# Gathering some groups of layer 3 ahead of its attention sum, 25 row blocks instead of 26 in two stages, and layer 3's weights loaded in layer 2

### Which function is being tuned?

```python
# layer 0
transformed = einsum('ni,rio->rno', x, weight)           # 16 relations
x = norm(x + segment_sum(transformed[type, src] * edge_weight, dst))
# layer 2: messages from relu([h[src], h[dst], attr] @ eW1 + eb1) @ eW2 + eb2, summed by dst, and an update
# layer 3, 4 heads of 64
h = x @ W
e = leaky_relu(a_src[src] + a_dst[dst])                  # a_src, a_dst: h times att_src, att_dst, by head
e_exp = exp(e - segment_max(e, dst)[dst])
out = segment_sum(h[src] * e_exp / denom[dst], dst)      # with self loops
x = norm(x + unit(relu(out + bias)))
```

### Which lines change?

Four of the 14 laps (7, 9, 11, 13) get their rows another way in the six later trips of the attention sum. While the logits run, GpSimd fills laps 0 to 6 with the first seven groups; through laps 7 to 13 it then gathers those 24 later groups (96 indirect DMAs), and stores each as one plain block of 512 KB in memory. After that it fills laps 7 to 13 with their first groups. In the attention sum SP loads each stored group back with one plain DMA when its lap comes free, and GpSimd gathers only the other ten of every 14. VectorE waits on the load instead of the gather for these groups.

The relation rows of layer 0 and the message tables of layer 2 are made for 25 row blocks, not 26. Layer 3's weight matrix and attention vectors are loaded, and their product columns computed, in the middle of layer 2's node stage, into a buffer that stays for the whole kernel; other stages use the same buffer for small tables of theirs.

```diff
+EARLY = (7, 9, 11, 13)
...
+            with sp.Fori(0, HW - 1) as it:
                 for h in range(2):
-
-                    sp.wait_ge(paired, PAIRS * (2 * it + h) + PAIRS)
-                    sp.dma_start(x_t[:, h, :, :],
-                                 ins["x_t"].rearrange("(c k) n -> k c n", c=KC)[:, :, bass.ds((2 * it + h) * P, P)]
-                                 ).then_inc(x_in[h], 16)
+                    load_window(it, h)
+            load_window(HW - 1, 0)
...
-            with pe.Fori(0, HW) as it:
+            def transform_window(it, h):
+                pe.wait_ge(x_in[h], 16 * it + 16)
...
+                    transform_window(it, h)
+            transform_window(HW - 1, 0)
-            pe.wait_ge(out_dve, (NW + 1) * (PAIRS // 2))
+            pe.wait_ge(out_dve, (NL + 1) * (PAIRS // 2))
...
-def layer2_nodes(nc, st, weights):
+def layer2_nodes(nc, st, ins, weights):
...
+        att_in = sem("att_in")
...
+        @block.sync
+        def _(sp):
+            sp.dma_start(st.gat_w[:, :, 0:D], ins["L3_W"].rearrange("(c k) f -> k c f", k=P)).then_inc(att_in, 16)
+            sp.dma_start(st.gat_att[:, 0, :], ins["L3_att_src"].rearrange("h c -> (h c)").partition_broadcast(P)).then_inc(att_in, 16)
+            sp.dma_start(st.gat_att[:, 1, :], ins["L3_att_dst"].rearrange("h c -> (h c)").partition_broadcast(P)).then_inc(att_in, 16)
...
+            def attention_columns():
+
+                dve.wait_ge(att_in, 48)
+                for k in range(KC):
+                    last = dve.tensor_tensor(product_w[:, k, :, :], st.gat_w[:, k, 0:D].unsqueeze(1).broadcast_to([P, 2, D]),
+                                             st.gat_att[:], ALU.mult)
+                link(last)
+                for k in range(KC):
+                    last = dve.tensor_reduce(st.gat_w[:, k, D:D + 2 * HEADS],
+                                             product_w[:, k, :, :].rearrange("p s (a c) -> p (s a) c", c=CH), AX.X, ALU.add)
+                link(last)
+
             for p in range(PAIRS):
+                if p == PAIRS // 2:
+                    attention_columns()
...
-            dve.wait_ge(loaded, 48)
-            for k in range(KC):
-                dve.tensor_tensor(product_w[:, k, :, :], w[:, k, 0:D].unsqueeze(1).broadcast_to([P, 2, D]), att[:], ALU.mult
-                                  ).then_inc(chain, 1)
-            for k in range(KC):
-                dve.wait_ge(chain, k + 1)
-                dve.tensor_reduce(w[:, k, D:D + 2 * HEADS], product_w[:, k, :, :].rearrange("p s (a c) -> p (s a) c", c=CH),
-                                  AX.X, ALU.add).then_inc(w_set, 1)
...
+        back = [sem(f"back{u}") for u in range(LAPS)]
+        early_out = [sem(f"early_out{u}") for u in range(LAPS)]
+        OWN, SPARE = LAPS // 2, LAPS - LAPS // 2
+        early = [LAPS * it + u for it in range(1, TRIPS) for u in EARLY]
+        passes = [len(range(lap - OWN, len(early), SPARE)) if lap >= OWN else 0 for lap in range(LAPS)]
...
+            for lap in EARLY:
+                sp.sem_inc(back[lap], 16)
...
             sp.wait_ge(turned_out, 2 * TURNS)
             sp.dma_start(arena[:, 0:NL * D].rearrange("p (w f) -> p w f", w=NL), st.gat_rows.rearrange("(w p) f -> p w f", p=P)
                          ).then_inc(own_in, 16)
+            for lap in range(OWN, LAPS):
+                sp.wait_ge(early_out[lap], 16 * passes[lap])
+            for n, g in enumerate(early):
+                sp.wait_ge(folded, g - LAPS + 3)
+                sp.dma_start(rings[g % LAPS].rearrange("p k f -> p (k f)"), st.early_rows[n, :, :]).then_inc(back[g % LAPS], 16)
...
-            for t in range(NT):
-                g = t // GROUP
-                if g >= LAPS and t % GROUP == 0:
+            def gather_group(g, lap):
+                for k in range(GROUP):
+                    pool.indirect_dma_start(rings[lap][:, k, :], None, st.gat_rows,
+                                            bass.IndirectOffsetOnAxis(ap=st.src[:, GROUP * g + k:GROUP * g + k + 1], axis=0)
+                                            ).then_inc(arrived[lap], 16)
+
+            def put_away(n):
+
+                lap = OWN + n % SPARE
+                pool.wait_ge(arrived[lap], 16 * GROUP * (n // SPARE + 1))
+                pool.dma_start(st.early_rows[n, :, :], rings[lap].rearrange("p k f -> p (k f)")).then_inc(early_out[lap], 16)
+
+            for g in range(OWN):
+                gather_group(g, g)
+            for n, g in enumerate(early):
+                lap = OWN + n % SPARE
+                if n >= SPARE:
+                    pool.wait_ge(early_out[lap], 16 * (n // SPARE))
+                gather_group(g, lap)
+                if n >= 2:
+                    put_away(n - 2)
+            put_away(len(early) - 2)
+            put_away(len(early) - 1)
+            for g in range(OWN, NG):
+                if g in early:
+                    continue
+                if g < LAPS:
+                    pool.wait_ge(early_out[g], 16 * passes[g])
+                else:
                     pool.wait_ge(folded, g - LAPS + 3)
-                pool.indirect_dma_start(rings[g % LAPS][:, t % GROUP, :], None, st.gat_rows,
-                                        bass.IndirectOffsetOnAxis(ap=st.src[:, t:t + 1], axis=0)
-                                        ).then_inc(arrived[g % LAPS], 16)
+                gather_group(g, g % LAPS)
...
-                dve.wait_ge(arrived[lap], 16 * GROUP * (TRIP // LAPS * it + u // LAPS) + 16 * GROUP)
+                if lap in EARLY:
+                    dve.wait_ge(arrived[lap], 16 * GROUP * (passes[lap] + 1))
+                    dve.wait_ge(back[lap], 16 * it + 16)
+                else:
+                    dve.wait_ge(arrived[lap], 16 * GROUP * it + 16 * GROUP * (passes[lap] + 1))
...
+        st.early_rows = nc.dram_tensor("attention_early_table", [len(EARLY) * (TRIPS - 1), P, GROUP * D], F32, kind="Internal").ap()
...
-        st.src_rows = rows("message_src_table", HID2)
+        st.src_rows = nc.dram_tensor("message_src_table", [NL * P, HID2], F32, kind="Internal").ap()
...
-        st.rel_rows = nc.dram_tensor("relation_table", [NP * RELS, D], F32, kind="Internal").ap()
+        st.rel_rows = nc.dram_tensor("relation_table", [NL * P * RELS, D], F32, kind="Internal").ap()
+        columns = D // P * (D + 2 * HEADS)
+        st.gat = sb("gat", [P, columns + 2 * D])
+        st.gat_w = st.gat[:, 0:columns].rearrange("p (k f) -> p k f", k=D // P)
+        st.gat_att = st.gat[:, columns:columns + 2 * D].rearrange("p (s f) -> p s f", s=2)
```

More of the change, by code:

```diff
@@ L71 @@
 SLOPE = 0.2
-assert NG % TRIP == 0 and TRIP % LAPS == 0 and TRIP % 2 == 0 and EP % (CHUNKS * P) == 0 and N <= NL * P
+assert NG % TRIP == 0 and TRIP == LAPS and TRIP % 2 == 0 and EP % (CHUNKS * P) == 0 and N <= NL * P
 assert TURN * FINE * 2 == 2 * P and BODY % TURN == 0 and 0 < REST < TURN // 2 and REST % 2 == 0 and FINE * 2 * NG >= N and COUNTS <= 512
@@ L367, in transform_by_relation @@
         has_few = sb("has_few", [1, NG], I32)
-        split = sb("split", [P, 2, NT], I32)
+        split = st.gat[:, 0:2 * NT].bitcast(I32).rearrange("p (h t) -> p h t", h=2)
         highs_in, plan_set, plan_out, plan_in, moved = (sem(n) for n in ("highs_in", "plan_set", "plan_out", "plan_in", "moved"))
@@ L380, in _, with load_window @@
                 sp.dma_start(to[:], ins[name]).then_inc(rows_in, 16)
-            with sp.Fori(0, HW) as it:
+            def load_window(it, h):
+                sp.wait_ge(paired, PAIRS * (2 * it + h) + PAIRS)
+                sp.dma_start(x_t[:, h, :, :],
+                             ins["x_t"].rearrange("(c k) n -> k c n", c=KC)[:, :, bass.ds((2 * it + h) * P, P)]
+                             ).then_inc(x_in[h], 16)
+            with sp.Fori(0, HW - 1) as it:
                 for h in range(2):
-                    sp.wait_ge(paired, PAIRS * (2 * it + h) + PAIRS)
-                    sp.dma_start(x_t[:, h, :, :],
-                                 ins["x_t"].rearrange("(c k) n -> k c n", c=KC)[:, :, bass.ds((2 * it + h) * P, P)]
-                                 ).then_inc(x_in[h], 16)
+                    load_window(it, h)
+            load_window(HW - 1, 0)
             sp.dma_start(st.x[:].rearrange("p (w f) -> p w f", w=NW),
@@ L399, in _ @@
             pe.sem_inc(paired, 2 * PAIRS)
-            with pe.Fori(0, HW) as it:
-                for h in range(2):
[L402 to L406, removed]
-                        for k in range(KC):
-                            last = pe.matmul(banks[b][:], x_t[:, h, k, :], st.rel_weights[:, b, :, k, :],
-                                             start=(k == 0), stop=(k == KC - 1))
-                        last.then_inc(paired, 1)
+            def transform_window(it, h):
+                pe.wait_ge(x_in[h], 16 * it + 16)
+                for b in range(PAIRS):
+                    pe.wait_ge(st.rel_loaded[b], 16)
```

(141 more changed lines are left out.)

### What did one profiled run look like?

The page is one execution under the profiler, slowest core; times in us unless marked ns, Lnnn a source line. Parts: engine busy times, 40 slices in busy tenths (PEclk is TensorE's granted clock), DMA queues, the critical chain, the costliest instruction groups (busy, mean ns, idle before and its releaser), DMA issues. The chain is left out here.

```text
span 3238.8 us, 53034 instructions
## 1 busy us (share of the span) xinstructions
PE 2527.4 (78%) x11615; PEld 1232.2 (38%) x11675; DVE 1764.9 (54%) x4817; ACT 958.3 (30%) x2100; POOL 1257.4 (39%) x1243
## 2 busy tenths in 40 slices
PE   5999966767659999998699999989958945644440
PEld 2444422222226666653233333358842212322220
DVE  3444476777764232221288888844446766644447
ACT  1222145555542110002255555533210002111114
POOL 0000067777740000001267777721108005777770
PEclk9999967777769999999899999999989975555555
DMA  4444534444442222323588888820027533333331
GB/s 142 165 165 165 208 122 136 144 140 144 133 133 72 72 82 82 102 72 121 194 261 263 263 263 264 264 77 1 1 58 214 134 82 104 92 100 99 99 98 41
DMA packets 190209, 434.69 MB, mean 134 GB/s; under 512 B 50620, under 2 KB 90563, under 8 KB 186580
## 3 DMA queue, kind: packets, MB, share of 16 engines
q0 software_dynamic: 69056, 205.60, 21.4%
q1 hardware_dynamic: 109748, 163.93, 15.8%
q10 hardware_dynamic: 11104, 61.94, 4.7%
HBM read 332.09 MB, written 99.25 MB: 133 GB/s over the span
## 5 line engine op out<-in xcount | busy, mean ns | idle before, releaser
L1641 POOL DMA_INDIRECT l2e_from_src<-message_src_table,src x392 | 378.9, 967 | 275.1 <-POOLq L1637 104.0
L730 POOL DMA_INDIRECT l_ring<-relation_table,src_type x392 | 393.8, 1005 | 127.1 <-issue 80.0
L1815 PE MATMUL l2e_edge_sum<-l2e_w_mix,l2e_mix 128*128 128x512 f32 x776 | 360.7, 608 | 27.1 <-DVE l2e_mix L1680 25.8
L408 PE MATMUL rel_pair<-rel_weights,rel_x_t 128*128 128x512 f32 x832 | 360.0, 596 | 21.7 <-DMA rel_x_t<-in_x_t 21.7
L2598 POOL DMA_INDIRECT l3a_near_ring<-attention_table,src x196 | 212.3, 1083 | 304.6 <-PE l3a_bank L2758 181.7
L1650 ACT ACTIVATE l2e_hidden<-l2e_hidden 128x512 f32<-128x512 f32 x392 | 242.3, 630 | 251.6 <-DVE l2e_hidden L1721 249.4
L1721 DVE TENSOR_TENSOR l2e_hidden<-l2e_edge_sum,l2e_from_src 128x512 f32<-128x512 f32 x392 | 256.3, 687 | 9.7 <-PE l2e_edge_sum L1815 3.5
L408 PEld LDWEIGHTS rel_pair<-rel_weights,rel_x_t 128*128 128x128 f32 x832 | 159.0, 191 | 221.9 <-issue 221.9
L1815 PEld LDWEIGHTS l2e_edge_sum<-l2e_w_mix,l2e_mix 128*128 128x128 f32 x776 | 140.3, 190 | 248.6 <-issue 155.2
L1512 POOL MEMSET acc<- 128x13312 f32 x1 | 11.2, 11192 | 528.0 <-POOLq L1030 528.0
L2598 POOL DMA_INDIRECT acc<-attention_table,src x168 | 188.3, 1121 | 51.2 <-issue 51.2
(11 more groups left out here) (438 smaller groups left out, 4267.8 us busy)
## 6 DMA issues: line engine op xcount, KB each, us to landing
relation_table<-acc ACTq DMA_DIRECT2D x26, 2048.0 KB, 6.5
l_few_counts<-adjacency_table SPq DMA_DIRECT2D x50, 416.0 KB, 3.2
adjacency_table<-l_counts SPq DMA_DIRECT2D x25, 800.0 KB
l_few_counts<-adjacency_table SPq DMA_DIRECT2D x50, 384.0 KB, 3.8
l3a_row_bytes<-edge_byte_table SPq DMA_DIRECT2D x98, 192.0 KB, 3.4
l2e_dst_all<-dst_by_group_table SPq DMA_DIRECT2D x98, 128.0 KB
l2e_mix<-in_edge_attr_t SPq DMA_DIRECT2D x98, 128.0 KB
l2e_w_mix<-message_dst_table SPq DMA_DIRECT2D x98, 128.0 KB
```

The lines of the kernel that those rows point to most:

```text
L408: last = pe.matmul(banks[b][:], x_t[:, h, k, :], st.rel_weights[:, b, :, k, :], start=(k == 0), stop=(k == KC - 1))
L730: pool.indirect_dma_start(ring[:, t % RING, :], None, st.rel_rows, bass.IndirectOffsetOnAxis(ap=st.src_type[:, t:t + 1], axis=0)).then_inc ...
L1641: pool.indirect_dma_start(from_src[:, k, :], None, st.src_rows, bass.IndirectOffsetOnAxis(ap=st.src[:, t:t + 1], axis=0)).then_inc(src_in[ ...
L1815: pe.matmul(edge_sum[k][:], mix[:, h, k * P:(k + 1) * P], w_mix[:, h, :], start=True, stop=True).then_inc(attr_summed, 1)
```

### How long did it take before?

| | |
|---|---|
| time, median of 3 | 3248.55 us |
| profiled execution | 3240.28 us, span 3238.8 us |
| PE busy | 2527.4 us (78%) |
| DVE busy | 1764.9 us (54%) |
| GpSimd (POOL) busy | 1257.4 us (39%) |
| DMA | 434.69 MB, mean 134 GB/s |

### What happened to the run time?

Change in run time: -2.9%.

The changed kernel takes 3149.36 us (median of 4 runs, 3148.15 to 3157.89) against 3246.66 us before (median of 4). The ratio is 0.9707, 95% interval 0.969 to 0.9723: about 97 us less. The forecast was 3132 us, with a range of 3105 to 3165 us.

What follows compares the result with a forecast made beforehand. It took GpSimd's gathers to bound layer 3's attention sum before, with gathers and the engine chain close together after; 100 + 14 + 3 + 6 - 7 = 116 us less gave 3132 us, range 3105 to 3165.

Steps and rivals of the forecast that it cites:

- freed from the pace of GpSimd's gathers: Layer 3's attention sum: with 60 of 84 groups left to gather inside it, it takes 360 us, about 100 us less.
- both limits: Layer 3's attention sum after the change: GpSimd needs 318 us, or 343; the chain of VectorE, TensorE and ScalarE 350 us.
- the chain's pace of 3.57 us per group: Layer 3's attention sum: without waiting for rows, VectorE, TensorE and ScalarE need 3.57 us per group, 350 us for 98.
- The sum before: Layer 3's attention sum before the change: 84 groups at 5.3 us are 445 us, some 455 to 465 with start and end.
- One row block less: Layer 0: one of 26 row blocks less saves 14 us where TensorE is the limit.
- The early weights: Before layer 3's rows: loading the weights early takes away a wait of 6.2 us, counted as 6 us.
- layer 2's tables: Layer 2's message tables: one row block less saves an estimated 3 us, from six matmuls.
- the moved traffic: Layer 3's logits: 96 gathers and 24 stores moved ahead find room, but bring DMA closer to full; about 7 us subtracted.
- The feared crowding: Layer 3's logits: stores and gathers crowd small loads, laps 7 to 13 slip 130 us or more; 3265 us, slower: 0.03.

### Why was the prediction right in direction and range, and 17 us too low?

**The main cause: the attention sum was freed from the pace of GpSimd's gathers.** In layer 3's sum GpSimd gathered 84 groups of rows at 5.4 us each (336 gathers in 354.6 us, and 102.1 us between them), and VectorE waited 160.4 us for them. With 24 of these groups gathered while the logits run, the sum fell from 472.1 to 386.6 us. With the early gathers undone and all else of the change kept it was 473.4 us again, and the kernel lost 79 of its 97 us. The forecast named this step, and it was right.

**After the change another limit holds, the chain of VectorE, TensorE and ScalarE.** The forecast said so as well, and put both limits close together. With half of the remaining gathers left out of the sum it took 385.5 us instead of 386.6: the gathers no longer set its length.

**The step that failed: the chain's pace of 3.57 us per group was read from a stretch without a jump.** It came from the 50 us between 2750 and 2800 us of the kernel before. VectorE's loop jumps back once per trip of 14 groups, and then waits before the trip's first fold mask (the matrix by which TensorE folds a group's slots). In that kernel two such waits ended just before the window and just behind it:

```profile
2749.71 0.29 DVE L2906 TENSOR_TENSOR l3a_fold<-iota,l2g_slot_row 128x128 f32<-128x128 f32 x1 [4.78 <-issue]
...
2804.59 0.29 DVE L2906 TENSOR_TENSOR l3a_fold<-iota,l2g_slot_row 128x128 f32<-128x128 f32 x1 [4.29 <-issue]
```

After the change the pace between two jumps is close to what was read (the 13 steps from 2745.9 us to the trip's last fold mask at 2792.8 us take 3.61 us each), but five jumps with waits of 5.7 to 5.9 us come on top. With two trips in each pass of the loop, so three jumps less, the sum took 371.5 us, which is 5.0 us per jump and, by that estimate, 25 us for five; with no jump at all it took 360.1 us. The forecast had 360 us for the sum; 386.6 less 25 is 361.6. The sum before was also put too low, at about 460 us where it took 472.1, since the gathers needed 5.4 us per group and not 5.3. By luck that error made up for almost half of the other, and the gain came out at 85.5 us where 100 was forecast.

The Trainium skill's page "Runtime: NRT & Kernel Launch", section "Instruction fetch mechanics", says that a taken branch to a target outside the window held for the engine forces a fetch of the code before it can go on, and that fetching is mostly hidden in straight code. The traces agree with both: the waits sit at the jump back (5.7 to 5.9 us), and with all trips written out no wait at that place is over 1.0 us. In the 6 us of one such wait the queue of instructions moved three packets, and three in the 28 us from 2812 us on. That the jump costs the time is shown; that the fetch is what it waits for is not shown by itself.

**Layer 0: a term sized by the wrong engine.** One row block less was put at 14 us, TensorE's share. TensorE did finish 15.1 us earlier (its last matmul at 383.4 instead of 398.5 us), but VectorE still had to copy visit keys for layer 0's edges, until 396.5 us, and the flags that end the stage came at 397.5 instead of 405.8 us: 8.3 us were won.

**The small terms held.** The early weights gave 5.9 us where 6 were forecast; layer 2's tables gave 2.0 us where 3 were forecast, from six matmuls less (there are eight less); and the moved traffic cost 4.8 us where 7 were subtracted. Only the place of that cost was another: the stage of the logits kept its 178 us at a DMA share of 0.9, and VectorE's waits for loads from memory behind it grew, the longest from 12.3 to 16.3 us. The feared crowding that would have made the kernel slower did not come.

### What carries over to other kernels?

When a transfer that bounds a loop is moved away, ask what the loop costs without it, and read that over whole passes, jump included: a window between two jumps shows the body alone. A wait that recurs once per pass with no releaser can be told by writing two passes out: about half of the waits must go. When a stage gets shorter on its busiest engine, look at what the others still have to do at its end.

### What did the runs show that was not expected?

- A jump back in VectorE's loop costs the sum about 5.0 us once nothing else hides it. TensorE's loop over the same trips shows nothing like it: at its six jumps back the next weight load came after 0.87 or 0.88 us, where over the whole sum it is 0.7 to 1.3 us.
- Writing out the loop helped the kernel before as well, by 12.1 us of the sum, though the gathers set its pace: the gathers themselves became shorter, 342.1 instead of 354.6 us in all, and only those that start while a multiply of VectorE runs (1.19 instead of 1.33 us each).
- A gather on GpSimd takes 0.95 us, but longer when it starts while one of VectorE's multiplies runs. Two rows of the timeline of the kernel after show it:

```profile
2803.10 1.23 DVE L2978 TENSOR_TENSOR l3a_near_ring<-l3a_near_ring,l3a_weights 128x1024 f32<-128x1024 f32 x1
2803.30 1.85 POOL L2660 DMA_INDIRECT acc<-attention_table,src  x1 [0.30 <-issue]
```

  It started 0.2 us into the multiply and ended 0.82 us after it, as if its work had begun only then. So did all 94 gathers of the kernel before's sum that start during a multiply: they end 0.81 to 0.84 us after it. Those that start just ahead of a multiply are not held up (0.95 us on average). The Trainium skill's page "SBUF — State Buffer", section "Who interferes with whom", says that a VectorE instruction with two inputs in SBUF contends with a GpSimd instruction that reads SBUF. The trace agrees, as the gather takes its row numbers from SBUF: 1.85 us beside such a multiply, against 0.95 us.
